# A decoder layer with routed experts: experts of 15 tiles packed in two register words, the weight split moved from GpSimd to ScalarE and VectorE, the gates of batch 0 taken within the scores

## What was changed

Three things change. First, the experts of a batch's 15 tiles are written as digits to the base 8 in two words, eight tiles in the first and seven in the second; TensorE loads two values for each batch and works out each tile's expert by division and remainder, and its two offsets by a product, where before it loaded 30 ready offsets. Second, the split of the 16 weight halves leaves GpSimd: ScalarE copies the high part (`split_high`) and VectorE subtracts the low part (`split_low`), two halves at a time, among the token tiles of cross attention and four within the scores of batch 1; GpSimd splits the bias rows in seven steps within attention's steps 3 to 9 instead of after its last. Third, the exponential of batch 0's gates is taken after score tile 17 of 20 instead of after all of them, the transposes of x2 and the logits move from score tiles 10 and 12 to 12 and 14, and the map of tiles of batch 0 comes after the first token tile of batch 1.

```diff
--- before.py
+++ after.py
@@ -64,10 +64,11 @@
 VALUE_MAX = [3, 6, 9, 12, 15, 18]
 
 TURN_AT, PROJ_AT, X1T_AT = 9, 12, 19
-X2T_AT = 10
+X2T_AT = 12
 XTR_AT, XPROJ_AT = 6, 13
 LAST_TR_AT, LAST_PROJ_AT = 1, 4
-LOGITS_AT = 12
+LOGITS_AT = 14
+SPLIT_AT, GATES_AT = (2, 3, 9, 10), 17
 QT_CHUNKS = QT * XCH
 V_GROUPS = XOB + RH
 
@@ -76,6 +77,7 @@
 GT = 2 * TB // P + NE - 1
 TILES = NB * GT
 ER = 2 * F + 2 * D
+DIGITS = 8
 ZW = D + 2
 UP_BANK = [(0, 3), (4, 5)]
 HIDDEN_BANK, ROWS_T_BANK, DOWN_BANK = 1, 2, [6, 7]
@@ -177,7 +179,7 @@
         gamma_col = cut(columns, 2 * P + NE, 1)
         row_id = cut(columns, 2 * P + NE + 1, 1)
 
-        rows_bc = sb("rows_bc", [P, 4 * HD + 2 * NE + D + QT + NE * NE + GT])
+        rows_bc = sb("rows_bc", [P, 4 * HD + 2 * NE + D + QT + NE * NE + 2 * GT])
         lambdas = cut(rows_bc, 0, 2, 2, HD)
         br_bc = cut(rows_bc, 4 * HD, NE)
         ranks = cut(rows_bc, 4 * HD + NE, NE)
@@ -185,6 +187,7 @@
         fills = cut(rows_bc, 4 * HD + 2 * NE + D, QT)
         earlier = cut(rows_bc, 4 * HD + 2 * NE + D + QT, NE, NE)
         tile_id = cut(rows_bc, 4 * HD + 2 * NE + D + QT + NE * NE, GT)
+        tile_digit = cut(rows_bc, 4 * HD + 2 * NE + D + QT + NE * NE + GT, GT)
         identb = sb("identb", [P, P], BF16)
         maskb = sb("maskb", [P, P], BF16)
         tri_ones = sb("tri_ones", [P, 2, P], BF16)
@@ -232,7 +235,7 @@
         gatew = sb("gatew", [P, 8, NT, NE])
         both = sb("both", [P, NT, NE], BF16)
         slots_i = sb("slots_i", [P, NB, 2, QT], I32)
-        tile_at = sb("tile_at", [P, NB, GT, 2], I32)
+        tile_map = sb("tile_map", [P, NB, 2], I32)
         select = sb("select", [P, NB, GT], BF16)
         expert_rows = sb("expert_rows", [96, ER], BF16)
         beta = sb("beta", [NE, D])
@@ -335,7 +338,7 @@
             "xtr_ready", "xtr_copied", "xproj_ready", "x2_ready", "x2T_ready", "x2T_copied", "hi_done", "split_done",
             "up_ready", "gelu_done", "tanh_done", "hidden_done", "hT_ready", "hT_copied", "down_ready", "logits_ready",
             "gate_exp_in", "gate_exp", "both_ready", "prefix_ready", "slots_ready", "tiles_ready", "xT_ready", "x_high",
-            "x_low", "rest_ready", "z_ready", "gatesT_ready", "gatesT_copied", "beta_ready", "beta_added", "bias_step",
+            "x_low", "rest_ready", "z_ready", "gatesT_ready", "gatesT_copied", "beta_ready", "beta_added", "bias_split",
             "squared", "squares_summed", "x1_counted", "x1_rooted", "pool_step", "proj_added", "final_scales",
             "first_ready", "stored")}
         alone_loaded = [sem(f"alone_loaded{n}") for n in range(4)]
@@ -668,6 +671,14 @@
                     nc.scalar.copy(xattnT[:, n % 2, 4 * half:4 * half + 4, :],
                                    bank[6 + half].rearrange("p (k t) -> p k t", k=4)).then_inc(S["xtr_copied"], 1)
 
+            def split_high(n):
+
+                e, m = SPLIT_ORDER[n // 2], n % 2
+                act.wait_ge(w_loaded[m], 16 * (n // 2 + 1))
+                if n == 0:
+                    act.wait_ge(S["bias_split"], 1)
+                nc.scalar.copy(w_all[:, 0, e, m, :], w_raw[:, m, :]).then_inc(S["hi_done"], 1)
+
             def gate_exponentials(b):
 
                 own = slice(b * QT, (b + 1) * QT)
@@ -690,10 +701,18 @@
                         copy_outputs(QT - 1)
                     if b == 1 and k == X2T_AT:
                         copy_x2T(0)
-                if b == 1:
-                    gate_exponentials(0)
+                    if b == 1 and k in SPLIT_AT:
+                        split_high(6 + SPLIT_AT.index(k))
+                    if b == 1 and k == GATES_AT:
+                        gate_exponentials(0)
                 for t in range(QT - 1):
+                    if b:
+                        split_high(10 + 2 * t)
+                        split_high(11 + 2 * t)
                     copy_outputs(QT * b + t)
+                    if b == 0:
+                        split_high(2 * t)
+                        split_high(2 * t + 1)
             copy_outputs(NT - 1)
 
             def high_rows(n):
@@ -791,6 +810,26 @@
                 link(nc.gpsimd.tensor_scalar(v, mv[:, :, 1], LN_EPS, None, ALU.add))
                 root(y, v, tmp).then_inc(S["x1_rooted"], 1)
 
+            def split_expert_rows(step):
+
+                own = slice(2 * F, 2 * F + D)
+                if step == 0:
+                    pool.wait_ge(S["bias_loaded"], 16 * 3)
+                    link(nc.gpsimd.tensor_scalar(raw_rows[:, own], raw_rows[:, own], 2.0, None, ALU.mult))
+                    link(nc.gpsimd.tensor_copy(expert_rows[:, :], raw_rows[:, :]))
+                if step in (1, 2):
+                    half = slice(ER // 2 * (step - 1), ER // 2 * step)
+                    link(nc.gpsimd.tensor_tensor(raw_left[:, half], raw_rows[:, half], expert_rows[:, half], ALU.subtract))
+                if step == 3:
+                    link(nc.gpsimd.tensor_copy(expert_rows[32:64, :], raw_left[32:64, :]))
+                    link(nc.gpsimd.tensor_copy(expert_rows[64:96, :], raw_left[64:96, :]))
+                if step in (4, 5):
+                    half = slice(ER // 2 * (step - 4), ER // 2 * (step - 3))
+                    link(nc.gpsimd.tensor_tensor(raw_left[64:96, half], raw_left[64:96, half], expert_rows[64:96, half], ALU.subtract))
+                if step == 6:
+                    nc.gpsimd.tensor_copy(expert_rows[64:96, :], raw_left[64:96, :]).then_inc(S["bias_split"], 1)
+                    pool.wait_ge(S["bias_split"], 1)
+
             for i in range(STEPS):
 
                 if i >= 2:
@@ -806,6 +845,9 @@
                     blocks = pr[i % 2][:, h, 0:TB].rearrange("p (j t) -> p j t", j=QT)
                     nc.gpsimd.affine_select(out=blocks, in_=blocks, compare_op=ALU.is_ge, fill=0.0, base=0,
                                             pattern=[[0, QT], [1, P]], channel_multiplier=-1).then_inc(S["masked"], 1)
+                if 3 <= i < 10:
+                    pool.wait_ge(S["masked"], GH * (i + 1))
+                    split_expert_rows(i - 3)
                 if i == ROOTS_BODY - 1:
                     pool.wait_ge(S["head_done"], NG // 2)
                     nc.gpsimd.tensor_tensor(turned[0], attn_flat(0), attn_flat(0), ALU.mult).then_inc(S["squared"], 1)
@@ -818,28 +860,6 @@
                         ins = scale_heads(nc.gpsimd, 0, t)
                     ins.then_inc(S["attn_ready"], 1)
 
-            def split_expert_rows():
-
-                pool.wait_ge(S["bias_loaded"], 16 * 3)
-                own = slice(2 * F, 2 * F + D)
-                link(nc.gpsimd.tensor_scalar(raw_rows[:, own], raw_rows[:, own], 2.0, None, ALU.mult))
-                link(nc.gpsimd.tensor_copy(expert_rows[:, :], raw_rows[:, :]))
-                link(nc.gpsimd.tensor_tensor(raw_left[:, :], raw_rows[:, :], expert_rows[:, :], ALU.subtract))
-                link(nc.gpsimd.tensor_copy(expert_rows[32:64, :], raw_left[32:64, :]))
-                link(nc.gpsimd.tensor_copy(expert_rows[64:96, :], raw_left[64:96, :]))
-                link(nc.gpsimd.tensor_tensor(raw_left[64:96, :], raw_left[64:96, :], expert_rows[64:96, :], ALU.subtract))
-                link(nc.gpsimd.tensor_copy(expert_rows[64:96, :], raw_left[64:96, :]))
-
-            def split_weights(at):
-
-                e = SPLIT_ORDER[at]
-                for m in range(2):
-                    pool.wait_ge(w_loaded[m], 16 * (at + 1))
-                    nc.gpsimd.tensor_copy(w_all[:, 0, e, m, :], w_raw[:, m, :]).then_inc(S["hi_done"], 1)
-                    pool.wait_ge(S["hi_done"], 2 * at + m + 1)
-                    nc.gpsimd.tensor_tensor(w_all[:, 1, e, m, :], w_raw[:, m, :], w_all[:, 0, e, m, :].bitcast(F32),
-                                            ALU.subtract).then_inc(S["split_done"], 1)
-
             def scatter(b, t):
 
                 for k in range(2):
@@ -851,19 +871,6 @@
                     nc.gpsimd.indirect_dma_start(gathered[b][:, t, k, :], None, results[b],
                                                  slot_index(b, t, k)).then_inc(taken_in[b][t], 16)
 
-            split_expert_rows()
-            pool.wait_ge(S["exp_done"], UNITS * STEPS)
-            pool.wait_ge(S["attn_ready"], NB)
-            pool.wait_ge(S["proj_added"], NB)
-            pool.wait_ge(S["otr_done"], PAIRS)
-            for at in range(NE):
-                if at == 0:
-
-                    pool.wait_ge(S["xst_ready"], XT)
-                if at == NE - 3:
-
-                    pool.wait_ge(S["xpv_ready"], QT * XOB)
-                split_weights(at)
             pool.wait_ge(S["slots_zeroed"], 16 * NB)
             for b in range(NB):
                 pool.wait_ge(S["slots_ready"], b + 1)
@@ -1115,6 +1122,13 @@
                     nc.vector.tensor_tensor(xnegb[:, t, 1, :], xneg[:, t, :], xnegb[:, t, 0, :],
                                             ALU.subtract).then_inc(S["xneg_done"], 1)
 
+            def split_low(n):
+
```

(38 more changed lines are left out.)

## The program it belongs to

```python
def attention(x, w_attn, w_proj, lambdas, gamma):            # x: (2, 512, 128), 32 half heads of 4
    q, k, v = split(x @ w_attn)
    att = softmax(where(causal, q @ k.T * hd**-0.5 / sqrt(hd), -inf))
    att = att.reshape(B, H, 2, T, T); att = att[:, :, 0] - lambda_full * att[:, :, 1]
    out = (1 - LAMBDA_INIT) * rms_norm(att @ v) * gamma
    return out @ w_proj

def cross(x, ctx, Wq, Wk, Wv, Wo, bo):                        # 16 heads of 64, 154 keys
    return softmax((x @ Wq) @ (ctx @ Wk).T / 8) @ (ctx @ Wv) @ Wo + bo

def experts(x, Wr, br, Wi, bi, Wg, bg, Wo, bo, gamma, beta):  # 8 experts, the top 2 of each token, F = 512
    probs = softmax(x @ Wr + br)
    topw, topi = top_k(probs, 2)
    topw = topw / sum(topw)
    c = zeros((T, E)).at[arange(T)[:, None], topi].set(topw)
    h = gelu(x @ Wi[e] + bi[e]) * sigmoid(x @ Wg[e] + bg[e])
    y[e] = layernorm(x + h @ Wo[e] + bo[e], eps=1e-12) * gamma[e] + beta[e]
    return einsum('te,eth->th', c, y)

x = layernorm(x + attention(x, ...))
x = layernorm(x + cross(x, ctx_768, ...))
x = layernorm(x + experts(x, ...))
return x
```

## The kernel as it stood

| what | value |
|---|---|
| median of 3 runs | 512.45 us (509.69 to 512.62) |
| profiled execution: time | 511.54 us |
| profiled execution: span | 509.7 us |
| TensorE matmul busy | 421.0 us (83%) |
| TensorE weight load busy | 325.2 us (64%) |
| VectorE busy | 303.3 us (59%) |
| ScalarE busy | 211.7 us (42%) |
| GpSimd busy | 135.4 us (27%) |
| mean granted TensorE clock | 0.909 of full speed |
| chain that ended last | PE 65%, DVE 19%, issue 10%, ACT 4% |

### Its profile

The page is one execution under the profiler, slowest core; times in us unless marked ns, Lnnn a source line. Parts: engine busy times, 40 slices in busy tenths (PEclk is TensorE's granted clock), DMA queues, the critical chain, the costliest instruction groups (busy, mean ns, idle before and its releaser), DMA issues.

```text
span 509.7 us, 9531 instructions
## 1 busy us (share of the span) xinstructions
PE 421.0 (83%) x3520; PEld 325.2 (64%) x3520; DVE 303.3 (59%) x787; ACT 211.7 (42%) x407; POOL 135.4 (27%) x202
## 2 busy tenths in 40 slices
PE   6788999999999999989989899804989708999900
PEld 4556666666666775679976599703877606878700
DVE  7499788788879585473634342212586503657825
ACT  4625666666665745600115400202745403555400
POOL 8002333234543371185034050000032000410050
PEclk9799999999999999977989959966989957999965
DMA  5671541310100020033011243000014000110021
GB/s 152 219 223 36 124 115 36 107 31 24 44 23 4 2 94 1 1 103 104 1 41 43 82 116 89 0 0 1 12 37 115 22 0 7 48 33 22 23 63 31
DMA packets 37565, 28.40 MB, mean 56 GB/s; under 512 B 5936, under 2 KB 34456, under 8 KB 37520
## 3 DMA queue, kind: packets, MB, share of 16 engines
q1 hardware_dynamic: 35936, 25.28, 17.1%
q0 software_dynamic: 1024, 2.12, 1.6%
q10 hardware_dynamic: 560, 0.39, 0.3%
HBM read 17.91 MB, written 9.73 MB: 54 GB/s over the span
## 4 chain that ended last, share of the span: by engine, by line
PE 65%; DVE 19%; issue 10%; ACT 4%; DMA 1%; POOL 1%; POOLq 0%; SPq 0%; DVEq 0%; ACTq 0%
DVE neg_max L1013 7%; PE bank L1491 7%; PE duo L1443 6%; PE bank L1730 6%; PE bank L1476 4%; PE bank L1834 4%; PE duo L1803 4%; PE duo L1730 4%; PE duo L1647 3%; PE bank L1803 3%; PE duo L1816 2%; PE duo L1447 2%; PE duo L1593 2%; PE bank L1408 2%; PE bank L1639 2%
## 5 line engine op out<-in xcount | busy, mean ns | idle before, releaser
L651 ACT ACTIVATE probs<-bank 128x512 f32<-128x512 f32 x160 | 87.7, 599 | 46.9 <-PE bank L1476 46.0
L1013 DVE TENSOR_REDUCE neg_max<-duo 128x2 f32<-128x1024 f32 (+2 forms) x96 | 96.4, 1035 | 12.3 <-PE duo L1447 12.2
L807 POOL TENSOR_SCALAR_AFFINE_SELECT probs<-probs 128x512 f32<-128x512 f32 x64 | 40.4, 635 | 110.2 <-ACT probs L651 110.2
L1218 DVE SCALAR_TENSOR_TENSOR hidden<-gate,gelu 128x512 f32<-128x512 f32 x30 | 20.7, 691 | 65.6 <-ACT gate L713 65.4
L1800 PE MATMUL duo<-expert_rows,select 96*128 96x512 bf16 x30 | 12.7, 424 | 35.4 <-issue 35.4
L1491 PE MATMUL bank<-probs,v_now 128*32 128x128 f32 (+2 forms) x896 | 41.3, 322 | 0.0
L846 POOL DMA_INDIRECT slots<-x_both,slots_i x16 | 15.9, 993 | 95.3 <-DVE slots_i L1193 91.0
L851 POOL DMA_INDIRECT gathered<-results,slots_i x16 | 15.3, 957 | 96.1 <-DMA results<-z 91.9
L668 ACT COPY wkv<-bank 128x512 f32<-128x512 f32 x16 | 8.8, 588 | 70.8 <-PE bank L1639 70.8
L1109 DVE TENSOR_REDUCE xneg<-duo 128x3 f32<-128x462 f32 (+1 forms) x48 | 26.9, 581 | 17.4 <-PE duo L1595 17.2
L1730 PE MATMUL bank<-early,probs 128*128 128x65 f32 (+2 forms) x208 | 35.0, 315 | 0.0
(11 more groups left out here) (258 smaller groups left out, 928.3 us busy)
## 6 DMA issues: line engine op xcount, KB each, us to landing
v_all<-in_Wig SPq DMA_DIRECT2D x16, 256.0 KB, 2.8
stacks<-scratch SPq DMA_DIRECT2D x16, 128.0 KB, 2.2
wo_all<-in_Wo_e SPq DMA_DIRECT2D x4, 512.0 KB, 5.8
results<-z SPq DMA_DIRECT2D x30, 65.0 KB, 1.7
slots<-x SPq DMA_DIRECT2D x2, 960.0 KB, 4.9
scratch<-early SPq DMA_DIRECT2D x6, 256.0 KB, 3.7
scratch<-x SPq DMA_DIRECT2D x4, 256.0 KB, 2.5
x_both<-scratch SPq DMA_DIRECT2D x32, 32.0 KB, 1.8
```

The source lines that it names most:

```text
L651: nc.scalar.activation(to, source, ACT.Exp).then_inc(S["exp_done"], 1)
L807: nc.gpsimd.affine_select(out=blocks, in_=blocks, compare_op=ALU.is_ge, fill=0.0, base=0, pattern=[[0, QT], [1, P]], channel_multiplier=-1 ...
L1013: nc.vector.tensor_reduce(neg_max[:, s % 2, heads[0]:heads[-1] + 1, qt], source, AX.X, ALU.max, negate=True).then_inc(S["slot_free"], 1)
L1218: nc.vector.scalar_tensor_tensor(out=hidden[:, n % 2, :], in0=gate[:, n % 2, :], scalar=1.0, in1=gelu[:, n % 2, :], op0=ALU.add, op1=ALU.m ...
```

## Timing with the edit

The kernel now needs 10.9% less time.

The changed kernel takes 455.03 us (median of 4 runs, 454.69 to 456.3) against 511.17 us (4 runs); the ratio is 0.8906, 95% interval 0.8868 to 0.8945. That is 56 us, where 34 were forecast, and outside the range of 467 to 489. The span of the profiled execution went from 509.7 to 452.6 us.

What follows compares the result with a forecast made beforehand. TensorE was taken to bound the touched stages, except two long stretches where it idles. Loads, clock, gates, split with bias rows, and arithmetic: 512.45 - 32.5 - 3 - 4 + 2 + 3 = 478 us, range 467 to 489.

Steps and rivals of the forecast that it cites:

- the price of moving the split: Weight split from GpSimd to ScalarE and VectorE, in 222 to 262 us: should fit, charged 1 us of loss.
- The loads: Ahead of each batch's first expert tile: 56 of 60 register loads go at 0.58 us each, 32.5 us gained.
- 3 us of clock: First weight matmuls after each batch's load stretch: shorter wait should leave the clock up, some 3 us over both batches.
- The gates: Batch 0's gates, taken three score tiles earlier, are ready when TensorE asks in 289 to 331 us: 4 us gained.
- The arithmetic in registers: TensorE's sequencer, each tile's two addresses: division, remainder and product, mostly hidden behind queued matmuls, charged 3 us over 30 tiles.
- the way to "slower": Expert tiles: unhidden arithmetic repeated for ten dynamic slices, 30 to 60 us, up to about 525 us; chance of slower 0.03.
- The bias rows: Bias rows on GpSimd during attention: charged 1 us.
- the two terms that remove waits: Register loads ahead of the expert tiles, with their clock gain, and batch 0's earlier gates: 39.5 us forecast together.

## Review

### Why the direction was right and the size was not

The main cause of the outcome is the 56 register loads that TensorE no longer makes: with 30 loads a batch put back alone the kernel took 494.7 us, 39.6 more than the changed kernel's 455.0. The other two parts are worth 9.0 us (the gates put back alone: 464.1 us) and 8.5 us (the split put back on GpSimd alone: 463.5 us). The three add up to 57.1 us; 56.1 were measured. The forecast was 478 us, range 467 to 489, and the step of it that failed is the price of moving the split, set at 1 us of loss where it gained 8.5. With that term alone put right the sum is 468.5 us; the rest of the miss is in the sizes of the others.

- **The loads, right in mechanism, a little small.** I forecast 32.5 us of idle time, by 0.58 us a load, and 3 us of clock. Measured are 35.2 us of idle time and 4.4 us beside it. Dividing the visible gap by the number of loads gives too low a price, since a part of the loads does not show in the gap: with 15 loads a batch the gaps were 15.9 us in all and with 30 they were 35.4, so a load costs 0.65 us, about 1.8 us a batch do not show, and with 2 loads a batch 0.2 us are seen in all.
- **The split, wrong in sign, and the step that failed.** I charged 1 us for moving it to ScalarE and VectorE, "so this should fit", by asking only whether the engines that take it have room. It gained 8.5 us, because of what GpSimd's work did where it began. Beside it VectorE's eight 128x128 additions took 3.92 us instead of 1.70, TensorE waited 2.06 us for the maximum behind them, and the granted clock was 0.51 in the next 13.8 us, nearly all of them at 1.2 GHz. Eight extra instructions of GpSimd there, with no DMA traffic, cost the changed kernel 8.9 us (464.0 us), 6.9 of them in this stretch; starting the old split one token tile later made the old kernel 7.0 us faster (503.9 against 510.8 us) and kept the clock at 1.00. That the wait is what brings the clock down is argued from their coming together in these runs. A hint of the sign stood in the profile before: 222 to 262 us had TensorE at 39.3 of 40 us busy and a granted clock of 0.83. I read the first number and not the second.
- **What the Trainium skill says of it.** The page "SBUF — State Buffer", section "Who interferes with whom", says that a VectorE instruction with two inputs in SBUF contends with a GpSimd instruction that reads SBUF, and that the one that comes later is blocked. The trace agrees: the additions, with both inputs in SBUF, went from 1.70 to 3.92 us, while the maxima right behind them, which read PSUM, took 1.18 us a pair in both kernels. The section also names casts among those that can contend, under conditions on their operands; the 16-column cast of the maxima took up to 1.85 us before (at 190.31 us, beside GpSimd's split of the bias rows) and 0.17 after.
- **The gates, right in mechanism, less than half in size.** I took back 4 us; it is 9.0. I counted idle time, 3.4 us, and a bit of clock. (The exponential also comes two score tiles earlier, not three.) With the gates late TensorE waits 1.70 us for the picks and then makes 53 products in 10 us at a granted clock of 0.61, where the changed kernel makes 85 at 1.00. The slow stretch costs more than the wait ahead of it, and 2.3 of the 9.0 us lie later still, in the expert tiles, with another stretch at the lower clock.
- **The arithmetic in registers, charged 3 us, costs nothing that can be seen.** Tiles without side work follow each other at 3.38 us before and at 3.39 and 3.41 us after, and the same 43 steps between first products in batch 1 take 50.97 us before (428.76 to 479.73) and 51.02 after (371.65 to 422.67). First the kernel before, then after, the first product of such tiles:

```profile
361.64 0.38 PE L1800 MATMUL bank<-expert_rows,select 96*128 96x512 bf16 x1
...
365.02 0.38 PE L1800 MATMUL duo<-expert_rows,select 96*128 96x512 bf16 x1
```

```profile
363.92 0.38 PE L1827 MATMUL bank<-expert_rows,select 96*128 96x512 bf16 x1
...
367.31 0.38 PE L1827 MATMUL duo<-expert_rows,select 96*128 96x512 bf16 x1
...
370.72 0.38 PE L1827 MATMUL bank<-expert_rows,select 96*128 96x512 bf16 x1
```

  So the way to "slower", arithmetic repeated for each slice at 30 to 60 us in all, didn't come about either. Its 50 ns an operation was a guess that no run shows, and with it the sum would be 505 to 535 us, not up to 525.
- **The bias rows, charged 1 us, look even.** The first score of cross attention starts at 194.82 us before and 194.69 after: the work adds to GpSimd's load in the middle of attention and takes it from its end. It was not tried alone, so that it costs nothing is not shown.

With the measured terms in their places the sum is 511.2 - 39.6 - 9.0 - 8.5 = 454.1 us, against 455.0 measured. I had the two terms that remove waits right in kind and too low by 9.1 us together (39.5 against 48.6), charged 4 us for arithmetic and bias rows that cost nothing visible, and had one term wrong by 9.5 us and in its sign.

### What to carry to other kernels

Read the granted clock beside the busy share: a stretch that is wholly busy at a clock of 0.53 has nearly as much to give as one that is half idle. Here the long ones stood behind waits of 1.7 to 2.1 us, and removing such a wait with its cause was worth 7 to 9 us and not 2. That is no fixed price: two other waits of 1.97 and 1.87 us in the changed kernel were followed by no and by a short stretch at the lower clock, so look at the clock behind each wait before pricing it. When work leaves an engine, ask what it did to its neighbours as well as who has room for it, and before moving it try a later start. Where a sequencer reads its addresses from memory in bulk, pack them: the loads cost 0.65 us each on the path, and the unpacking had no cost that could be seen.

### What the runs showed of the hardware that I had not expected

- A wait of 1.70 to 2.11 us of TensorE was followed by a long stretch at the lower clock in four kernels: 0.51 over 13.8 us in the old one, 0.51 over 13.7 us with the split back on GpSimd, 0.54 over 11 us with GpSimd kept busy, 0.57 over 11.5 us with the gates late. Waits as long elsewhere were not: in the changed kernel 1.97 us was followed by 1.00 over 13.5 us, and 1.87 us by 0.60 over 4.3 us. What decides between them stays open.
- Value loads of TensorE from SBUF cost 0.65 us each in sequence (15.9 us of idle time with 30 loads, 35.4 with 60), and about 1.8 us of each batch's loads do not show as idle time.
- Division, remainder and product of register values for every tile left the distance of tiles at 3.4 us (3.38 before, 3.39 and 3.41 after).
- Eight VectorE additions with both inputs in SBUF took 3.77 to 3.97 us beside GpSimd copies and subtractions, and 1.69 to 1.70 us without.
